# One 160-column projection in place of two in a selective-scan decoder layer

**Profiler page.** How to read it: one execution, slowest core, us unless ns; L and a number is a source line. 1 busy time by engine, 2 the same in 40 slices (tenths; PEclk the granted TensorE clock), 3 DMA queues, 4 the chain that set the end, 5 groups by cost and what they waited for, 6 DMA issues and landing times.

```text
span 478.6 us, 8926 instructions
## 1 busy us (share of the span) xinstructions
PE 442.3 (92%) x3302; PEld 371.4 (78%) x3302; DVE 409.3 (86%) x593; ACT 393.1 (82%) x742; POOL 371.2 (78%) x340
## 2 busy tenths in 40 slices
PE   8788898989999999999999999999999999989695
PEld 7678898978787878888787878888787777777542
DVE  3968897888989898998989898998989999997733
ACT  3979888989898988989898989989898978795321
POOL 3766798888879798887879798887878898988410
PEclk9799999999999999999999999999999999999999
DMA  6492747410323231312323131302322112130201
GB/s 190 142 367 67 242 133 242 141 38 24 131 69 133 68 132 45 114 41 77 125 66 133 67 132 47 121 36 77 122 68 89 66 68 66 46 111 0 90 10 56
DMA packets 20317, 47.79 MB, mean 100 GB/s; under 512 B 2673, under 2 KB 3153, under 8 KB 18610
## 3 DMA queue, kind: packets, MB, share of 16 engines
q1 hardware_dynamic: 19698, 46.64, 28.5%
q10 hardware_dynamic: 576, 0.59, 0.5%
HBM read 42.89 MB, written 4.33 MB: 99 GB/s over the span
## 4 chain that ended last, share of the span: by engine, by line
PE 60%; DVE 26%; ACT 6%; issue 5%; POOL 1%; DMA 1%; SPq 0%; POOLq 0%; DVEq 0%; ACTq 0%
DVE h_sb L889 18%; PE bx_ps L563 14%; PE y_ps L563 13%; PE at_ps L704 9%; PE at_ps L563 4%; PE pj_ps L563 3%; PE pj_ps L596 3%; PE pj_ps L671 3%; PE pj_ps L573 3%; DVE st_sb L823 2%; PE pj_ps L579 2%; ACT a_sb L459 2%; PE at_ps L688 2%; ACT prod_sb L473 2%; DVE prod_sb L813 1%
## 5 line engine op out<-in xcount | busy, mean ns | idle before, releaser
L415 POOL TENSOR_TENSOR h_sb<-h_sb,C_sb 128x512 f32<-128x512 f32 x256 | 321.2, 1276 | 40.8 <-DVE h_sb L889 39.2
L889 DVE TENSOR_TENSOR_SCAN h_sb<-a_sb,bx_ps 128x512 f32<-128x512 f32 x256 | 304.4, 1205 | 15.8 <-PE bx_ps L563 12.3
L459 ACT ACTIVATE a_sb<-delta_sb,A_sb 128x508 f32<-128x508 f32 (+3 forms) x304 | 189.0, 642 | 0.8 <-DVE delta_sb L790 0.5
L473 ACT ACTIVATE prod_sb<-dx_sb,BC_sb 128x512 f32<-128x512 f32 x240 | 170.2, 712 | 1.4 <-PE bx_ps L563 1.4
L563 PE MATMUL bx_ps<-ident_sb,prod_sb 128*128 128x128 f32 x1024 | 158.1, 278 | 13.3 <-DVE h_sb L889 10.5
L563 PEld LDWEIGHTS bx_ps<-ident_sb,prod_sb 128*128 128x128 f32 x1024 | 119.2, 142 | 63.2 <-issue 35.2
L563 PE MATMUL y_ps<-ident_sb,h_sb 128*128 128x128 f32 x1024 | 153.2, 273 | 0.1
L563 PEld LDWEIGHTS y_ps<-ident_sb,h_sb 128*128 128x128 f32 x1024 | 119.8, 141 | 0.8 <-issue 0.5
L388 POOL TENSOR_TENSOR rstd_sb<-ve_sb,mhalf_sb 128x1 f32<-128x1 f32 x48 | 26.3, 548 | 52.6 <-DVE ve_sb L829 51.4
L704 PE MATMUL at_ps<-F_sb,x2T_sb 128*128 128x512 f32 x96 | 49.1, 593 | 0.0
L823 DVE BATCH_NORM_STATS2 st_sb<-at_ps 128x6 f32<-128x512 f32 x24 | 16.7, 696 | 19.8 <-PE at_ps L688 13.9
(11 more groups left out here) (134 smaller groups left out, 428.5 us busy)
## 6 DMA issues: line engine op xcount, KB each, us to landing
C_sb<-c_spread SPq DMA_DIRECT2D x13, 1024.0 KB, 4.8
delta_sb<-in_factors SPq DMA_DIRECT2D x32, 256.0 KB, 4.1
xT_in<-in_xT SPq DMA_DIRECT2D x16, 256.0 KB, 5.2
x_in<-in_x SPq DMA_DIRECT2D x16, 256.0 KB, 5.4
ctxT_in<-in_ctxT SPq DMA_DIRECT2D x14, 256.0 KB, 2.9
ctx_in<-in_ctx SPq DMA_DIRECT2D x14, 256.0 KB, 2.7
out<-o_sb SPq DMA_DIRECT2D x14, 256.0 KB, 2.1
C_sb<-c_spread SPq DMA_DIRECT2D x2, 768.0 KB, 4.2
```

The costliest lines, as they stand in the source:

```text
L415: nc.gpsimd.tensor_tensor(h, h, C_sb[:, v.i % 2, v.n, :], ALU.mult).then_inc(hc_ready, 1)
L459: nc.scalar.activation(a_sb[:, g % RA, 0:n, r, 1:], delta_sb[:, c, lanes(i)[0]:lanes(i)[-1] + 1, 1:], ACT.Exp, scale=A_sb[:, c, s:s + 1]). ...
L473: nc.scalar.activation(prod_sb[:, n % RP, r, :], dx_sb[:, j % IT, :], ACT.Copy, scale=BC_sb[:, j, s:s + 1]).then_inc(prod_ready, 1)
L889: nc.vector.tensor_tensor_scan(h_sb[:, k % RH, :], flat(a_sb[:, v.group % RA, v.n, :, :]), bx_ps[:, k % 2, :], 0.0, ALU.mult, ALU.add).the ...
```

**Starting point.**

| | before |
|---|---|
| time, median of 3 | 481.47 us |
| profiled execution, its own time | 480.39 us |
| its span | 478.6 us |
| PE busy | 442.3 us (92%) |
| PE weight loads (overlap PE) | 371.4 us (78%) |
| VectorE busy | 409.3 us (86%) |
| ScalarE busy | 393.1 us (82%) |
| GpSimd busy | 371.2 us (78%) |

**Computes.**

```python
A = -jnp.exp(A_log)
deltaBC = x @ W_dbc.T + b_dbc                       # 128 + 16 + 16 = 160 columns
delta_lo = deltaBC[..., :DT_RANK]                   # DT_RANK = 128
Bmat = deltaBC[..., DT_RANK:DT_RANK + D_STATE]      # D_STATE = 16
Cmat = deltaBC[..., DT_RANK + D_STATE:]
delta = jax.nn.softplus(delta_lo @ W_dt.T + b_dt)
deltaA = jnp.exp(delta[..., None] * A)
BX = delta[..., None] * Bmat[:, :, None, :] * x[..., None]
_, hs = jax.lax.associative_scan(_scan_combine, (deltaA, BX), axis=1)
y = jnp.einsum('blds,bls->bld', hs, Cmat) + D * x
...
x = _layernorm(x + attn(x))            # y above
x = _layernorm(x + xattn(x, ctx, mask))   # scores, softmax, readout over 128 context rows
x = _layernorm(x + ffn(x, factors))       # einsum('btd,rde->bte') / sqrt(8) + bias
```

**Modification.** For tiles 2 to 15 one group of matmuls with x transposed as the stationary operand gives all 160 columns with tokens on the partitions, in place of one group for the rank's 128 columns (rank on the partitions) and one for the 32 columns of B and C. ScalarE copies the 160 columns to SBUF; PE then transposes the rank's columns and C's 16 columns, each into its own part of the bank, and ScalarE copies both out, the copy of C having been VectorE's. The bias of the rank's columns comes in by the bias matmul in place of ScalarE's activation. Tiles 0 and 1 keep the two groups. The copied columns are kept in a ring of six tiles, and some small buffers are shared (`part_sb`, `mask_sb`), so that GpSimd waits for `biases_ready` before it uses the shared one. Slots of the projection and a few of the later steps are set anew.

```diff
@@ constants and slots
+NX = R + 2 * S
+NB = NX + P
+PRING = 6
-PROJECT = dict(lo=12, copy_lo=13, ct=13, copy_ct=14, z0=16, z1=17, store_ct=17, scale_x=14, sp_abs=18, sp_exp=18,
-               sp_ln=19, softplus_end=20, dT=21, delta_x=21, load_xT=8, load_x=8)
+PROJECT = dict(lo=12, copy_pr=12, ct=13, copy_lo=15, copy_ct=15, z0=16, z1=17, store_ct=19, scale_x=14,
+               sp_abs=18, sp_exp=19, sp_ln=19, softplus_end=20, dT=21, delta_x=21, load_xT=8, load_x=8)
 EARLY = {
-    2: dict(lo=1, copy_lo=2, ct=3, copy_ct=2, z0=5, z1=5, store_ct=4, ...
+    2: dict(lo=1, copy_pr=1, ct=2, copy_lo=2, copy_ct=3, z0=5, z1=5, store_ct=6, ...
-    3: dict(lo=10, copy_lo=12, ct=11, copy_ct=12, z0=14, z1=14, ...
+    3: dict(lo=10, copy_pr=10, ct=11, copy_lo=11, copy_ct=12, z0=14, z1=14, ...
-    4: dict(lo=20, copy_lo=21, ct=23, copy_ct=23, z0=26, z1=27, store_ct=27, ... sp_ln=30, softplus_end=29,
-            dT=31, delta_x=30, load_xT=16, load_x=17),
+    4: dict(lo=20, copy_pr=20, ct=21, copy_lo=22, copy_ct=22, z0=24, z1=26, store_ct=27, ... sp_ln=29, softplus_end=31,
+            dT=33, delta_x=32, load_xT=16, load_x=15),
 FINISH: z2_mean 12 -> 13, store_out 23 -> 24
-FACTORS = (4, 46)
+FACTORS = (4, 44)
@@ ScalarE
+            def copy_pr(t):
+                act.wait_ge(bc_ready, t + 1)
+                d = slice(R if t < 2 else 0, NX)
+                nc.scalar.activation(pr_sb[:, t % PRING, d], bc_bank(t)[:, d], ACT.Copy).then_inc(bc_copied, 1)
             def copy_lo(t):
-                act.wait_ge(lo_ready if t < 2 else bc_ready, t + 1)
-                nc.scalar.activation(lo_sb[:, :], bank(t)[:, 0:R], ACT.Identity, bias=blo_sb[:, :]).then_inc(lo_copied, 1)
-
-            def copy_bc(t):
-                act.wait_ge(bc_ready, t + 1)
-                nc.scalar.activation(BC_sb[:, t, :], bc_bank(t)[:, R:R + 2 * S], ACT.Copy).then_inc(bc_copied, 1)
+                act.wait_ge(ct_ready, t + 1)
+                nc.scalar.activation(lo_sb[:, :], bc_bank(t)[:, 2 * P:3 * P], ACT.Copy).then_inc(lo_copied, 1)
+
+            def copy_ct(t):
+                act.wait_ge(ct_ready, t + 1)
+                at_least(act, ct_stored, 16 * t)
+                nc.scalar.activation(ct_sb[:, :], bc_bank(t)[0:S, 3 * P:4 * P], ACT.Copy).then_inc(ct_copied, 1)
@@ PE
+            def proj_lo(t):
+                pe.wait_ge(xT_loaded[t % RX], 16 * (t // RX + 1))
+
+                pe.wait_ge(dx_ready, 1 if t == 2 else t)
+                at_least(pe, pT_copied, sum(finish_slot("x1T", f) < project_slot("lo", t) for f in range(NT - IT)))
+                for c in range(C):
+                    nc.tensor.matmul(bc_bank(t)[:, 0:NX], xT_in[:, t % RX, c, :], WdbcT_sb[:, c, :], start=c == 0, stop=False)
+                nc.tensor.matmul(bc_bank(t)[:, 0:NX], ones_sb[0:KB, :], biases_sb[:, 0:NX], start=False, stop=True
+                                 ).then_inc(bc_ready, 1)
             def proj_ct(t):
+
                 pe.wait_ge(bc_copied, t + 1)
-                transpose(bc_bank(t)[0:S, 0:P], BC_sb[:, t, S:2 * S]).then_inc(ct_ready, 1)
+                if t >= 2:
+                    transpose(bc_bank(t)[:, 2 * P:3 * P], pr_sb[:, t % PRING, 0:R])
+                transpose(bc_bank(t)[0:S, 3 * P:4 * P], pr_sb[:, t % PRING, R + S:NX], start=t < 2).then_inc(ct_ready, 1)
@@ VectorE
-            def copy_ct(t):
-                dve.wait_ge(ct_ready, t + 1)
-                at_least(dve, ct_stored, 16 * t)
-                nc.vector.tensor_copy(ct_sb[:, :], bc_bank(t)[0:S, 0:P]).then_inc(ct_copied, 1)
@@ GpSimd, before its first unit
             pool.wait_ge(ffn_bias_in, 16)
+
+            pool.wait_ge(biases_ready, PARTS)
             split_ffn_bias()
```

More of the change, by code:

```diff
@@ L25 @@
 KB = 32 * PARTS
-NB = 2 * S + P
+NX = R + 2 * S
+NB = NX + P
+PRING = 6
 EPS = 1e-5
@@ L61 @@
 LANE_NO = {(i, j): n for n, (i, j) in enumerate((i, j) for i in range(NI) for j in lanes(i))}
-PROJECT = dict(lo=12, copy_lo=13, ct=13, copy_ct=14, z0=16, z1=17, store_ct=17, scale_x=14, sp_abs=18, sp_exp=18,
-               sp_ln=19, softplus_end=20, dT=21, delta_x=21, load_xT=8, load_x=8)
+PROJECT = dict(lo=12, copy_pr=12, ct=13, copy_lo=15, copy_ct=15, z0=16, z1=17, store_ct=19, scale_x=14,
+               sp_abs=18, sp_exp=19, sp_ln=19, softplus_end=20, dT=21, delta_x=21, load_xT=8, load_x=8)
 EARLY = {
[L70 to L75, removed]
+    2: dict(lo=1, copy_pr=1, ct=2, copy_lo=2, copy_ct=3, z0=5, z1=5, store_ct=6, scale_x=0, sp_abs=4, sp_exp=5,
+            sp_ln=6, softplus_end=7, dT=9, delta_x=8, load_xT=-2, load_x=0),
+    3: dict(lo=10, copy_pr=10, ct=11, copy_lo=11, copy_ct=12, z0=14, z1=14, store_ct=13, scale_x=13, sp_abs=15,
+            sp_exp=15, sp_ln=16, softplus_end=16, dT=18, delta_x=18, load_xT=5, load_x=4),
+    4: dict(lo=20, copy_pr=20, ct=21, copy_lo=22, copy_ct=22, z0=24, z1=26, store_ct=27, scale_x=23, sp_abs=27,
+            sp_exp=28, sp_ln=29, softplus_end=31, dT=33, delta_x=32, load_xT=16, load_x=15),
 }
 FINISH = dict(z1_stats=0, z1_mean=2, rstd0=1, x1_norm=3, x1T=5, x1T_copy=5, scores=6, max=6, probs=8, rv=8, pn=9,
-              pT=10, pT_copy=10, readout=11, z2_stats=11, z2_mean=12, rstd1=12, z2_shift=14, x2_norm=16, x2T=16,
+              pT=10, pT_copy=10, readout=11, z2_stats=11, z2_mean=13, rstd1=12, z2_shift=14, x2_norm=16, x2T=16,
               x2T_copy=17, ffn0=18, ffn1=19, ffn2=20, ffn3=21, z3_stats=21, z3_mean=22, rstd2=23, z3_norm=25,
-              store_out=23, load_ctxT=9, load_ctx=13)
+              store_out=24, load_ctxT=9, load_ctx=13)
 LATE = {
@@ L159, in decoder_layer @@
         WdbcT_sb = sb("WdbcT_sb", P, C, R + 2 * S)
+        blo_sb = sb("blo_sb", P, 1)
         WdtT_sb = sb("WdtT_sb", P, D)
-        blo_sb = sb("blo_sb", P, 1)
         A_sb = sb("A_sb", P, C, S)
@@ L174, in decoder_layer @@
         lo_sb = sb("lo_sb", P, P)
-        BC_sb = sb("BC_sb", P, NT, 2 * S)
+        pr_sb = sb("pr_sb", P, PRING, NX)
         ct_sb = sb("ct_sb", S, P)
@@ L209, in decoder_layer @@
         ffn_raw, ffn_rest = C_sb[0:KB, 1, 2, :], C_sb[0:KB, 1, 3, :]
-        part_sb = sb("part_sb", KB, NB, dt=BF16)
-        ffn_part_sb = sb("ffn_part_sb", KB, D, dt=BF16)
-        mask_sb = sb("mask_sb", 1, NT * P, dt=U8)
+        part_sb = sb("part_sb", KB, D, dt=BF16)
+        mask_sb = prod_sb[0:1, 5, 0, :].bitcast(U8)
         fac_in = [flat(delta_sb[:, n % C, 8 + 4 * (n // C):12 + 4 * (n // C), :]) for n in range(RF)]
@@ L251, in decoder_layer @@
         fac_added, fsum_copied, F_ready = map(sem, ("fac_added", "fsum_copied", "F_ready"))
-        lo_copied, first_rest_ready = sem("lo_copied"), sem("first_rest_ready")
-        lo_ready, bc_copied, ct_ready, ct_copied, z_ready, abs_done, spexp_done, spln_done, delta_ready = map(
-            sem, ("lo_ready", "bc_copied", "ct_ready", "ct_copied", "z_ready", "abs_done", "spexp_done", "spln_done",
+        lo_ready, lo_copied, first_rest_ready = sem("lo_ready"), sem("lo_copied"), sem("first_rest_ready")
+        bc_copied, ct_ready, ct_copied, z_ready, abs_done, spexp_done, spln_done, delta_ready = map(
+            sem, ("bc_copied", "ct_ready", "ct_copied", "z_ready", "abs_done", "spexp_done", "spln_done",
                   "delta_ready"))
@@ L316, in _ @@
             load_x(1)
-            sp.dma_start(mask_sb[:, :], mask).then_inc(mask_in, 16)
+            sp.dma_start(mask_sb, mask).then_inc(mask_in, 16)
             load_xT(2)
@@ L376, in split_ffn_bias @@
                     v = ffn_raw if part == 0 else ffn_rest
-                    nc.gpsimd.tensor_copy(ffn_part_sb[:, :], v).then_inc(ffn_step, 1)
+                    nc.gpsimd.tensor_copy(part_sb[:, :], v).then_inc(ffn_step, 1)
                     pool.wait_ge(ffn_step, 2 * part + 1)
                     rows = slice(32 * part, 32 * part + 32)
-                    nc.gpsimd.tensor_copy(ffn_bias_sb[rows, :], ffn_part_sb[rows, :]).then_inc(ffn_bias_ready, 1)
+                    nc.gpsimd.tensor_copy(ffn_bias_sb[rows, :], part_sb[rows, :]).then_inc(ffn_bias_ready, 1)
                     pool.wait_ge(ffn_bias_ready, part + 1)
                     if part < PARTS - 1:
-                        nc.gpsimd.tensor_tensor(ffn_rest, v, ffn_part_sb[:, :], ALU.subtract).then_inc(ffn_step, 1)
+                        nc.gpsimd.tensor_tensor(ffn_rest, v, part_sb[:, :], ALU.subtract).then_inc(ffn_step, 1)
                         pool.wait_ge(ffn_step, 2 * part + 2)
@@ L427, in _, with first_copy_lo @@
                 act.dma_start(dst, src).then_inc(loaded, 16)
-            def copy_lo(t):
-                act.wait_ge(lo_ready if t < 2 else bc_ready, t + 1)
-                nc.scalar.activation(lo_sb[:, :], bank(t)[:, 0:R], ACT.Identity, bias=blo_sb[:, :]).then_inc(lo_copied, 1)
-            def copy_bc(t):
-                act.wait_ge(bc_ready, t + 1)
-                nc.scalar.activation(BC_sb[:, t, :], bc_bank(t)[:, R:R + 2 * S], ACT.Copy).then_inc(bc_copied, 1)
+            def copy_pr(t):
+                act.wait_ge(bc_ready, t + 1)
```

(67 more changed lines are left out.)

**Effect.** Change in run time: -1.7%.

| | before | after |
|---|---|---|
| time, median of 4 | 481.12 us | 473.62 us (472.54 to 473.96) |
| ratio to before | | 0.9826, 95% interval 0.9807 to 0.9846 |
| profiled execution, its own time | 480.39 us | 473.79 us |
| its span | 478.6 us | 472.0 us |
| PE busy | 442.3 us | 436.8 us |

The gain is 7.5 us, where 4.5 us was forecast; the time lies just under the range given (473.8 to 480.8 us).

A forecast was written before the change was run, and what follows sets the result against it. PE was taken to bound the stretch where tiles are projected. Gains of 4.1 us (PE) and 0.9 us (VectorE), less 0.5 us for the longer way to the softplus, took 481.5 to 477.0 us, range 473.8 to 480.8 us.

The forecast's parts named there:

- The terms of PE's work: Tile projection on PE: eight 160-column matmuls 1.11 us, wider bias row 0.05, new transpose 0.11; 1.27 us against 1.72.
- the share of it that lands: Whole kernel: 0.65 of PE's saving shortens the time, from PE's 60% of the chain of waits; 4.1 us.
- PE's 6.3 us: PE's projection work: 0.45 us less a tile, 6.3 us over 14 tiles.
- the 0.9 us for VectorE: VectorE without the copy of C: a quarter of 3.5 us counted as gain, 0.9 us.
- The slots: New slots should keep PE's share; 0.5 us taken off for the longer way from projection to softplus.
- The rival named: ScalarE's added copies delay products PE waits for: 6.7 us lost against 5.0 gained, 483.2 us; chance of slower 0.11.
- The term for the copy of C: Copy of C leaves VectorE, 0.25 us 14 times, 3.5 us in all; a quarter counted, 0.9 us.

**Why the forecast had the direction right and the size too small.**

**The main cause.** The kernel got faster because PE's projection of a tile takes 1.16 us in place of 1.72 us, and because the new slots let all of that count. The first half is shown by the run that split the projection again and left everything else as changed. Its projection took 0.68 us more. Its step, the time from one tile's product delta·x to the next tile's in the middle part, was 0.67 us longer (26.85 against 26.18 us), and it took 485.3 us against 473.6 us. Without the merging nothing is left of the gain, as the step before the change was 26.84 us. (The 11.7 us are more than 14 tiles at 0.68 us, 9.5 us; in that run's profile PE's granted clock was 0.83 and 0.66 in two early stretches where the changed kernel had 1.00.) The second half is shown by the run with all slots as before, in which the same work gained 3.1 us and not 7.5 us.

**The terms of PE's work were right.** The forecast put eight 160-column matmuls at 1.11 us from the costs at 128 and 512 columns, the wider bias row at 0.05 us more and the new transpose at 0.11 us. Measured: 1.09 us, 0.07 us for the bias, which is 0.05 us more than the 0.02 us before, and 0.22 us for two transposes where there was one. The 32-column matmuls had taken 0.10 us each beside 0.11 us for 128 columns, so four times fewer columns had saved next to nothing. By the Trainium skill, page "TensorE: Matmul & The Clock Gate", section "LDWEIGHTS (loading the stationary operand)", a weight load's time goes by its columns and not by the contraction; its formula gives an estimate of 107 ns for 128 columns. The trace agrees: each of the 32-column matmuls had a 128-column weight load of its own, and these started 0.11 us apart, each 0.19 us long and overlapping the next, while the matmuls took 0.10 us a piece.

**The step that failed is the share of it that lands.** The forecast counted 0.65 of PE's 6.3 us, because PE made up 60% of the chain of waits of the whole execution. That was the wrong measure, and it took back what the forecast had itself read, that PE bounds this part. The middle part repeats from tile to tile, and PE was idle for only 2.27 of 80.5 us there before the change. That VectorE's scans have 26% of the chain does not mean that PE stands still for so long: it does other tiles' work beside them. Off the merged projection everything lands, as the split showed. The step fell by 0.66 us: 0.45 us is PE's work (0.56 saved, 0.11 added), and 0.21 us comes besides, as PE waits 0.4 us less for scans and gives part of that back in small waits for ScalarE. (By the busy time of three steps work and idle time fell by about 0.3 us a step each; the ends of matmuls are modelled, so that division is rough.) The 0.21 us is not the merging's: with the projection split, PE's work of a tile was 0.12 us (1.84 against 1.72) and 0.11 us more than before the change, and yet the step was the same. Which single edit it belongs to isn't settled; the new place of the second norm's mean and the change of engine for C's copy are worth 0.05 and 0.06 us of a step, when put back alone. With 9 steps from tile 6 to tile 15 the fall is 5.9 us, with 2.2 us before them.

How much lands also hangs on the slots. With all slots as before the step fell by 0.28 us only, 0.62 of PE's 0.45 us. That this is near the 0.65 counted is chance: what held PE up in that run was ScalarE's work between projection and attention, for which PE waited 0.2 us a tile, and not its share in the chain. No run split the projection in those slots. All of PE's 6.3 us and the 0.9 us for VectorE would have made 7.2 us, near the 7.5 us measured, and that sum too has luck in it, as it leaves out the 0.21 us a step.

**The slots were priced with the wrong sign.** The forecast took 0.5 us off for the longer way from projection to softplus and held that new slots would only keep PE's share. With all slots as before the same work took 478.45 us, a gain of 3.1 us and so less than the 4.5 us forecast; with the new row of projection slots alone added it took 474.23 us. So the row is worth 4.2 us. Its main point is the softplus exponential, one slot later than before, behind the copy of the transposed x2 that PE waits for. Put back alone it cost 5.9 us (479.56 us), since it stood again with its 0.63 us between projection and that copy, where ScalarE was busy 10.20 of 10.23 us. No run moved the exponential alone in the kernel before. Its trace speaks against a gain there: PE has no wait for that copy in three steps, and ScalarE stands idle 0.5 us a tile ahead of it, waiting for VectorE.

**The rival named was real, and the slots kept it away.** The strongest way to a slower kernel was said to be that ScalarE's added copies delay what PE waits for. In the changed kernel with the exponential in its old slot that kind of wait stands in the trace: PE waits 0.4 us a tile for ScalarE, the step is 26.80 us against 26.84 us before the change, and nearly all of the step's gain is lost. It came to no loss against the kernel before, though, in any run in which the projection was merged. That ScalarE is busy 91% of the stretch (36.56 of 40 us) doesn't tell that; that it has no idle time between two given points does.

**The term for the copy of C came out near.** A quarter of VectorE's 3.5 us, 0.9 us, was counted. With the copy on VectorE at its old slot the kernel took 474.30 us, 0.7 us more than with it on ScalarE, a difference at the edge of the noise. The quarter came from VectorE's share in the chain, the measure that failed for PE, so the near number doesn't confirm it. One slot later, behind a scan, it took 477.73 us, as PE then stood 0.5 us a tile waiting for it.

**What hid part of the gain.** In the profiled executions the end, from the last tile's product on, was 1.5 us longer after the change, with PE's granted clock at 0.50 for part of it and the same instructions taking 1.6 us more there. Without it 8.1 us would have been gained there in place of 6.6 us.

**What to carry to other kernels.**

Where tiles repeat with an equal step, price a change by the step: find the engine or the path through the engines that sets it, and count in full what is taken off an instruction on it, whatever share an engine has in the chain over the whole run. Then look at whether the same slots still keep the path there. When work is moved to an engine that is not the busiest, look for the stretch between what it waits for and what others wait for from it; if that has no gap, moving one instruction that nobody needs yet behind the point can be worth as much as the change itself. And a copy's place in an engine's order can cost more than its duration (0.5 us for one of 0.25 us here).

**What was not expected of the hardware.**

PE's granted clock fell to its lower level in stretches that differ from kernel to kernel. After the change, near the end (columns as in the stretches above):

```profile
440.00:444.00 4.00, 2.36 (x17) 1.87 (x17) 2.28 (x8) 1.27 (x2) 0.55 (x1) 1.00 0.69 228
444.00:446.00 2.00, 0.12 (x2) 0.07 (x2) 1.27 (x6) 0.95 (x3) 0.55 (x1) 1.00 0.18 69
446.00:448.00 2.00, 1.90 (x8) 1.03 (x8) 0.19 (x1) 1.16 (x3) 0.00 (x0) 0.75 0.00 0
448.00:450.00 2.00, 2.00 (x7) 0.92 (x6) 0.00 (x0) 0.00 (x0) 0.00 (x0) 0.50 0.00 0
```

and the same work before the change:

```profile
448.00:452.00 4.00, 2.17 (x17) 1.86 (x17) 2.31 (x7) 1.26 (x2) 0.55 (x1) 1.00 0.66 222
452.00:454.00 2.00, 0.23 (x3) 0.00 (x0) 1.27 (x6) 0.95 (x3) 0.55 (x1) 1.00 0.22 84
454.00:458.00 4.00, 3.79 (x22) 2.68 (x23) 0.35 (x3) 1.16 (x3) 0.00 (x0) 1.00 0.00 0
```

Both have PE idle most of the time just before, 2.5 of 6 us busy after and 2.4 of 6 us before, and only the first then runs at 0.50, that is 1.2 GHz, until about 450 us. PE's work from the transposes at 445.93 us to those at 450.75 us took 4.82 us there, and 3.24 us (454.12 to 457.36 us) in the kernel before: 1.6 us for the same instructions. The stretches from tile 15's product to the end fall in two groups for the same reason. In the kernel before, with C's copy on VectorE in the later slot, with the split projection and with the new projection row alone they took 111.9 to 112.0 us, and the clock stayed at 1.00 until the last 4 us. In the other five, the changed kernel among them, they took 113.5 to 113.8 us, and the clock was at 0.50 for 2 us or more between 444 and 456 us. It differs between executions of one kernel too: with the new projection row alone the mean clock was 0.983 in a run of 475.63 us and 0.998 in one of 473.74 us. Differences of medians under 1 us are to be read with that in mind. By the Trainium skill, page "TensorE: Matmul & The Clock Gate", section "What's actually happening", the gate halves the clock after the engine has been idle and lifts it after it has been busy. The trace agrees on the two levels and on the idle time ahead of the fall; that some kernels were spared is not explained by any run here.
